# Row statistics of z by accumulating ScalarE passes in place of bn_stats

## The chip, the cores and the metric

The kernel runs on one Trainium2 chip, on 8 cores at once, each with its own share of the tokens and no traffic between them. The metric is the device time in microseconds of the slowest core. A core has TensorE (PE, matmuls), VectorE (DVE), ScalarE (ACT), GpSimd (POOL) and SyncE (SP), which starts the DMAs here. Each engine has its own queue of instructions and goes through it in order; they wait for each other through semaphores that are written out by hand in this kernel.

## What is computed

A linear-attention layer and a gated feed-forward layer, each with a residual and a layer norm behind it (post-norm). Cut to what matters:

```python
def layernorm(x, eps=1e-5):
    m = mean(x, -1); v = var(x, -1)
    return (x - m) / sqrt(v + eps)

# attention: q, k, v = x @ Wqkv.T + b; rmsnorm and rotary on q and k; relu; a linear
# attention over the sequence; out = rmsnorm(attn @ Wout.T + bout) * gout
y = layernorm(x + attention(x))

# feed-forward: xr, xk mix each token of y with the token before it
r = sigmoid(xr @ W_r.T)
k = square(relu(xk @ W_k.T))
z = y + r * (k @ W_v.T)
out = layernorm(z)
```

x is 16 x 1024 x 512, float32. A core has 2 sequences, 2048 tokens, in 16 tiles of 128 tokens x 512 channels.

## The kernel before

All matmuls are done in float32r with operands split into a high and a low part, three matmuls for each product of 128 rows (`product`, lines 383 to 394). The work goes through 33 slots. In slots 0 to 15 the q, k, v products of the tiles run, with attention 9 slots behind. From slot 16 on (`MIX_START`) the feed-forward runs in 8 blocks of two tiles (b = 0 to 7), two slots for each: the first (`not second` in the code) has the key products, the first receptance product and the end of tile 2b-1; the second has the value products and tile 2b. As attention runs 9 slots behind, its last tiles (n up to 15) are still in the slots of blocks 0 to 4: their transposes, products with the folded weights (`o_product`), norms and residuals are interleaved with the feed-forward. Blocks 5 to 7 have none.

What each engine does for z of tile t, in the order of time: TensorE's `value_product(t)`; DVE multiplies with the gate (`gated`, line 1027); POOL adds y (`z_residual`, 1242 to 1244); DVE takes `z_stats` (1033), bn_stats and bn_aggr through `row_stats` (988); POOL makes 1/sqrt(var+eps) and -mean/std (`inverse_std`, `mean_shift`, 1216 to 1228); ScalarE writes the normalised tile to `z_out` (`z_write`, 753); SP stores it.

For h = x + attention output of tile n: TensorE's `o_product(n)` onto a bias that ScalarE put into psum_o (`o_bias`, 632); ScalarE squares it with an accumulator (`o_squares`, 657); POOL `o_rms`; DVE `o_norm` (982); POOL `residual`; DVE `h_stats` (994); POOL `inverse_std`, `mean_shift`; ScalarE `y_write` (748). `q_high` on ScalarE (694) and `q_low` on DVE (977) split the transposed q of the next attention tile for TensorE.

The queues are written out by hand. In the first slot of a block:

- ScalarE (lines 843 to 857): q_high, o_bias, mixed_high twice, z_write(2b-2), key_act twice, y_write, o_squares, z_write(2b-1), gate_of(2b).
- DVE (1126 to 1142): o_norm, q_low, gated(2b-1), y_transpose, q_denominator, key_low(0), q_scale, h_stats, z_stats(2b-1), key_low(1).
- POOL: mixed_low, residual, mixed_low, z_residual(2b-1), statistics of h, statistics of z(2b-1).

In the second slot:

- ScalarE (858 to 879): q_high, before_part (a scaled copy for the mix with the token before) eight times with o_bias and two mixed_high among them, y_write, o_squares, gate_of(2b+1).
- DVE (1143 to 1171): o_norm, q_low, q_denominator, q_scale, y_transpose, mixed and gated(2b), h_stats, mixed_low, mixed, z_stats(2b).
- POOL: o_rms, token_before, residual, statistics of h, z_residual(2b), o_rms of the next slot, statistics of z(2b).

The last tile (15) is done in two halves by DVE (`last_stats`, `last_write`).

Of the kernel before, what the change touches and what calls it, by code (L numbers as in the profile page):

```python
# [31 lines left out]
P = 128  # L32
# [9 lines left out]
def need(eng, sem, count):  # L42

    if count > 0:
        eng.wait_ge(sem, count)
# [6 lines left out]
def postnorm_layer(nc, x, x_T, w_kqv, b_kqv, g_kq, w_out, b_out, g_out, w_ffn, mu_rk,  # L52
# [31 lines left out]
    def sb(name, shape, dt=F32):  # L84
        return ctx.enter_context(nc.sbuf_tensor(name, shape, dt))

    def sem(name):
        return ctx.enter_context(nc.semaphore(name))
# [21 lines left out]
    with ctx:  # L110
# [84 lines left out]
        var_eps = sb("var_eps", [P, 2, TILES])  # L195
        inv_std = sb("inv_std", [P, 2, TILES])
        shift = sb("shift", [P, 2, TILES])


        psum_q = [bank("psum_q0"), bank("psum_q1")]  # L200
# [46 lines left out]
        t_r, a_g, t_w, d_z, p_z, d_zr = (sem(n) for n in ("t_r", "a_g", "t_w", "d_z", "p_z", "d_zr"))  # L247
        d_zs, d_zm, p_zv, p_zi, p_zh, a_zo, d_zo = (
            sem(n) for n in ("d_zs", "d_zm", "p_zv", "p_zi", "p_zh", "a_zo", "d_zo"))

        def chunks(psum):
            return psum[:, :].rearrange("p (c t) -> p c t", t=P)
# [332 lines left out]
        def _(act):  # L585
# [162 lines left out]
            def y_write(n):  # L748
                act.wait_ge(p_sh, n + 1)
                need(act, p_z, n - Y_RING + 1)  # L750
                normalised(0, y[:, n % Y_RING, :], h_sum[:, n % 2, :], n, a_yw)

            def z_write(t):
                act.wait_ge(p_zh, t + 1)
                need(act, stored[t % 2], 16 * (t // 2))
                normalised(1, z_out[:, t % 2, :], z[:, t % 2, :], t, a_zo)

# [58 lines left out]
            for s in range(MIX_START, SLOTS - 1):  # L816
                n, m = attn_tile(s), tail_tile(s)
                b, second = mix_slot(s)
                if s == MIX_START:
                    o_squares(m)  # L820
                    q_high(n)
                    o_bias(n)
                    take_kv(1)
                    for i in range(KC):
                        before_part(0, i)
                    take_transposes(1)
                    mixed_high(0, 0)
                    take_sums(1)
                    mixed_high(0, 1)
                    for i in range(KC, 2 * KC):  # L830
                        before_part(0, i)
                    o_squares(n)
                    for c in range(KC):
                        fold_high(1, c)
                    mixed_high(0, 2)
                    mixed_high(0, 3)
                    for c in range(KC):
                        mix_w_high(val_hi, val_stage, val_in, a_val, c)
                    y_write(m)
                    key_act(0, 0)  # L840
                    key_act(0, 1)
                    gate_of(0)
                elif not second:
                    if n is not None:
                        q_high(n)
                        o_bias(n)
                    mixed_high(b, 2)
                    mixed_high(b, 3)
                    z_write(BT * b - 2)
                    key_act(b, 0)  # L850
                    key_act(b, 1)
                    if m is not None:
                        y_write(m)
                    if n is not None:
                        o_squares(n)
                    z_write(BT * b - 1)
                    gate_of(BT * b)
                else:
                    if n is not None:
                        q_high(n)  # L860
                    if b + 1 < BLOCKS:
                        for i in range(KC):
                            before_part(b + 1, i)
                    if n is not None:
                        o_bias(n)
                    if b + 1 < BLOCKS:
                        mixed_high(b + 1, 0)
                        for i in range(KC, KC + 2):
                            before_part(b + 1, i)
                        mixed_high(b + 1, 1)  # L870
                        for i in range(KC + 2, 2 * KC):
                            before_part(b + 1, i)
                    if m is not None:
                        y_write(m)
                    if n is not None:
                        o_squares(n)
                    gate_of(BT * b + 1)
                    if b == BLOCKS - 1:
                        z_write(BT * b)

        @block.vector
        def _(dve):
# [147 lines left out]
                need(dve, a_zo, t - 1)  # L1030
                nc.vector.tensor_tensor(z[:, t % 2, :], psum_w[t % 2][:, :], gate[:, t % 2, :], ALU.mult).then_inc(d_z, 1)  # L1031

            def z_stats(t):
                dve.wait_ge(p_z, t + 1)
                row_stats(1, z[:, t % 2, :], t, d_zs, d_zm)

            def last_stats():

                dve.wait_ge(a_g, LAST + 1)
                dve.wait_ge(a_zo, LAST - 1)  # L1040
                dve.wait_ge(d_zm, LAST)
                for h, cols in enumerate(HALVES):
                    half_z = z[:, LAST % 2, cols]
                    dve.wait_ge(t_w, LAST + 1 + h)
                    nc.vector.tensor_tensor(half_z, last_banks[h][:, cols], gate[:, LAST % 2, cols], ALU.mult) \
                        .then_inc(d_z, 1)
                    dve.wait_ge(d_z, LAST + 1 + h)
                    nc.vector.tensor_tensor(half_z, half_z, y[:, LAST % Y_RING, cols], ALU.add).then_inc(d_zr, 1)
                    dve.wait_ge(d_zr, h + 1)
                    nc.vector.bn_stats(stats[:, 1, h, :], half_z).then_inc(d_zs, 1)  # L1050
                dve.wait_ge(d_zs, LAST + 2)
                nc.vector.bn_aggr(mean_var[:, 1, LAST, :], stats[:, 1].rearrange("p h s -> p (h s)")).then_inc(d_zm, 1)

            def last_write():
# [46 lines left out]
            for s in range(MIX_START, SLOTS):  # L1101
# [21 lines left out]
                elif b == BLOCKS:  # L1123
                    last_stats()
                    last_write()
                elif not second:
                    if m is not None:
                        o_norm(m)
                    if n is not None:
                        q_low(n)  # L1130
                    gated(BT * b - 1)
                    if s - Y_LAG < TILES:
                        y_transpose(s - Y_LAG)
                    if n is not None and n + 1 < TILES:
                        q_denominator(n + 1)
                    key_low(b, 0)
                    if n is not None and n + 1 < TILES:
                        q_scale(n + 1)
                    if m is not None:
                        h_stats(m)  # L1140
                    z_stats(BT * b - 1)
                    key_low(b, 1)
                else:
                    if m is not None:
                        o_norm(m)
                    if n is not None:
                        q_low(n)
                        if n + 1 < TILES:
                            q_denominator(n + 1)
                            q_scale(n + 1)  # L1150
                    if s - Y_LAG < TILES:
                        y_transpose(s - Y_LAG)
                    if b + 1 < BLOCKS:
                        mixed(b + 1, 0)
                        mixed(b + 1, 1)
                    if n is not None:
                        gated(BT * b)
                    if b + 1 < BLOCKS:
                        mixed(b + 1, 2)
                        mixed(b + 1, 3)  # L1160
                    if m is not None:
                        h_stats(m)
                    if b + 1 < BLOCKS:
                        mixed_low(b + 1, 0)
                        mixed_low(b + 1, 1)
                    if n is None:
                        gated(BT * b)
                    if b + 1 < BLOCKS:
                        for i in range(KC, 2 * KC):
                            mixed(b + 1, i)  # L1170
                    z_stats(BT * b)

        @block.gpsimd
        def _(pool):
# [42 lines left out]
            def inverse_std(place, n, have_var, eps_added, inverted):  # L1217
# [3 lines left out]
                pool.wait_ge(eps_added, n + 1)  # L1221
                nc.gpsimd.tensor_tensor(inv_std[:, place, n:n + 1], var_eps[:, place, n:n + 1], half[:, 1:2],  # L1222
                                        ALU.pow).then_inc(inverted, 1)

            def mean_shift(place, n, inverted, done):
                pool.wait_ge(inverted, n + 1)
# [51 lines left out]
            for s in range(MIX_START, SLOTS):  # L1278
# [12 lines left out]
                    for i in range(PAIRS):  # L1291
                        mixed_low(0, i)
                elif b == BLOCKS:
                    inverse_std(1, LAST, d_zm, p_zv, p_zi)
                elif not second:
                    mixed_low(b, 0)
                    if m is not None:
# [3 lines left out]
                    if m is not None:  # L1301
                        inverse_std(0, m, d_mv, p_ve, p_is)
                        mean_shift(0, m, p_is, p_sh)
                    inverse_std(1, BT * b - 1, d_zm, p_zv, p_zi)
                    mean_shift(1, BT * b - 1, p_zi, p_zh)
                else:
                    if m is not None:
                        o_rms(m)
# [6 lines left out]
                    z_residual(BT * b)  # L1315
                    if tail_tile(s + 1) is not None:
                        o_rms(tail_tile(s + 1))
                    inverse_std(1, BT * b, d_zm, p_zv, p_zi)
                    mean_shift(1, BT * b, p_zi, p_zh)


# [53 lines left out]
```

## Time and profile before

| | |
|---|---|
| time, median of 3 runs | 377.22 us (376.41 to 378.45) |
| the profiled execution | 376.0 us |
| its span on the slowest core (core 3) | 374.2 us (372.4 to 374.2 over the cores) |
| granted TensorE clock, mean of core 3 | 0.991 |
| busy: PE / DVE / ACT / POOL | 93% / 72% / 61% / 51% |
| HBM traffic | 30.4 MB, 81 GB/s |

The profile shows one execution. Busy is the time in which an engine had an instruction running; a busy PE is not PE at its peak, as its matmuls overlap. Idle time of an engine is followed by what ended it. The span is from the first to the last instruction of a core; the device time is a little longer.

### The profile page before, as it was taken

To read this page: it belongs to the slowest core of one execution; us is meant where nothing else is said; L and a number is where in the kernel's file an instruction comes from. 1 tells how busy PE (TensorE), PEld (TensorE's weight loads), DVE (VectorE), ACT (ScalarE), POOL (GpSimd) and SP (SyncE) were. 2 spreads that over 40 slices of the span, in tenths; PEclk is the share of its full clock that TensorE was granted. 3 is DMA by queue.
4 is the path that set the end of the run, shared out by engine and by line. 5 is a ranking of instruction groups with operands and counts; after the bars stand their busy time and mean duration, and the time that the engine had idled before them with its cause. 6 is when DMAs were issued, how large, how long until landed. Compare 5 with 4: busy or idle time off the path is not lost.

```text
span 374.2 us, 6445 instructions; the slowest of 8 cores (372.4 to 374.2 us)
## 1 busy us (share of the span) xinstructions
PE 347.8 (93%) x2159; PEld 282.0 (75%) x2159; DVE 269.1 (72%) x458; ACT 227.8 (61%) x463; POOL 191.6 (51%) x293
## 2 busy tenths in 40 slices
PE   4998999999999999999699999898998998899993
PEld 3676788887688888888568896785876987797973
DVE  2487666545779788987498987987897849673844
ACT  4576655556666566653779475485565677576651
POOL 1026655442336567655834286385474585616253
PEclk9999999999999999999989999999999999999998
DMA  7986110101101221145360152342332434241011
GB/s 192 309 282 173 30 29 30 31 28 56 58 1 58 59 84 30 44 145 98 118 133 2 28 109 64 77 105 70 71 98 59 84 88 96 74 99 43 30 56 56
DMA packets 54945, 30.83 MB, mean 82 GB/s; under 512 B 35584, under 2 KB 44416, under 8 KB 54912
## 3 DMA queue, kind: packets, MB, share of 16 engines
q1 hardware_dynamic: 54912, 30.42, 29.9%
q8 instruction: 17, 0.28, 0.3%
q14 instruction: 16, 0.13, 0.2%
HBM read 22.02 MB, written 8.39 MB: 81 GB/s over the span
## 4 chain that ended last, share of the span: by engine, by line
PE 41%; DVE 21%; issue 16%; POOL 13%; ACT 8%; DVEq 0%; POOLq 0%; ACTq 0%
DVE area L1011 4%; PE psum_k L389 4%; PE psum_k L392 4%; PE psum_k L391 4%; PE psum_v L389 4%; PE psum_q L389 3%; PE psum_q L392 3%; PE psum_q L391 3%; PE psum_v L391 3%; PE psum_v L392 3%; POOL inv_std L1222 3%; DVE stats L990 3%; DVE q_prod L954 2%; POOL area L1244 2%; PE psum_o L389 2%
## 5 line engine op out<-in xcount | busy, mean ns | idle before, releaser
L1179 POOL TENSOR_TENSOR area<-area 128x256 f32<-128x256 f32 x32 | 23.0, 739 | 55.7 <-DVE area L916 55.7
L1219 POOL TENSOR_SCALAR var_eps<-mean_var 128x1 f32<-128x1 f32 x32 | 9.9, 310 | 69.2 <-DVE mean_var L992 66.8
L389 PE MATMUL psum_q<-wa_hi,key_hi 128*128 128x256 f32 x128 | 37.0, 289 | 1.0 <-DVE wa_lo L1019 1.0
L389 PE MATMUL psum_v<-wa_hi,area_r 128*128 128x512 f32 (+1 forms) x92 | 36.9, 401 | 0.0
L391 PE MATMUL psum_q<-wa_lo,key_hi 128*128 128x256 f32 x128 | 36.2, 283 | 0.0
L392 PE MATMUL psum_q<-wa_hi,key_lo 128*128 128x256 f32 x128 | 36.2, 283 | 0.0
L391 PE MATMUL psum_v<-wa_lo,area_r 128*128 128x512 f32 (+1 forms) x92 | 35.5, 386 | 0.0
L392 PE MATMUL psum_v<-wa_hi,area_r 128*128 128x512 f32 (+1 forms) x92 | 35.4, 385 | 0.0
L1011 DVE SCALAR_TENSOR_TENSOR area<-area,mu 128x256 f32<-128x256 f32 x64 | 30.6, 533 | 4.4 <-ACT area L713 4.4
L745 ACT ACTIVATE y<-h_sum,shift,inv_std 128x512 f32<-128x512 f32 x16 | 13.1, 819 | 31.7 <-POOL shift L1227 31.7
L725 ACT ACTIVATE wa_hi<-area 128x512 fp32r<-128x512 f32 x32 | 19.6, 627 | 19.6 <-DVE area L1011 19.6
L389 PE MATMUL psum_o<-fold_hi,qT_hi 128*128 128x512 f32 x64 | 25.8, 403 | 6.0 <-ACT psum_o L606 6.0
L389 PE MATMUL psum_k<-wa_hi,area_r 128*128 128x512 f32 x64 | 26.5, 414 | 5.1 <-DVE wa_lo L886 3.7
L1244 POOL TENSOR_TENSOR area<-area,y 128x512 f32<-128x512 f32 x15 | 22.8, 1517 | 14.3 <-DVE area L1031 14.3
L1214 POOL TENSOR_TENSOR h_sum<-h_sum,x_res 128x512 f32<-128x512 f32 x16 | 22.0, 1376 | 14.3 <-DVE h_sum L985 14.3
L1179 POOL TENSOR_TENSOR q_ring<-area 128x256 f32<-128x256 f32 x32 | 24.5, 786 | 9.3 <-DVE area L916 9.3
L389 PE MATMUL psum_k<-wa_hi 128*128 128x512 f32 x64 | 25.6, 400 | 3.3 <-POOL wa_lo L1255 3.3
L713 ACT ACTIVATE area<-area,mu_rest 128x256 f32<-128x256 f32 x64 | 27.9, 499 | 0.0
L985 DVE SCALAR_TENSOR_TENSOR h_sum<-psum_o,rms,gain_o 128x512 f32<-128x512 f32 x16 | 12.0, 751 | 20.3 <-POOL rms L1208 20.3
L389 PE MATMUL psum_q<-wa_hi,area_r 128*128 128x512 f32 x64 | 25.8, 403 | 0.7 <-DVE wa_lo L886 0.7
L1024 DVE TENSOR_TENSOR area_r<-area,area_r 128x512 fp32r<-128x512 f32 x16 | 17.2, 1076 | 12.7 <-ACT area L736 12.7
L389 PEld LDWEIGHTS psum_q<-wa_hi,key_hi 128*128 128x128 f32 x128 | 24.5, 191 | 1.7 <-issue 1.6
(171 smaller groups left out, 1082.5 us busy)
## 6 DMA issues: line engine op xcount, KB each, us to landing
area<-x_T SPq DMA_DIRECT2D x16, 256.0 KB, 2.8
x_res<-x SPq DMA_DIRECT2D x16, 256.0 KB, 2.8
y_mid<-y_blocks SPq DMA_DIRECT2D x64, 64.0 KB
area<-y_mid SPq DMA_DIRECT2D x64, 64.0 KB, 2.8
out<-area SPq DMA_DIRECT2D x15, 256.0 KB, 2.1
y<-w_kqv SPq DMA_DIRECT2D x8, 256.0 KB, 7.2
y<-w_ffn SPq DMA_DIRECT2D x6, 256.0 KB, 8.8
q_ring<-w_kqv SPq DMA_DIRECT2D x4, 256.0 KB, 9.6
```

Source lines behind the costliest of these rows:

```text
L389: nc.tensor.matmul(psum, lhs_hi(c), rhs_hi(c), start=(c == 0 and not onto), stop=False, skip_group_check=onto)
L391: nc.tensor.matmul(psum, lhs_hi(c), rhs_lo(c), start=False, stop=False, skip_group_check=onto)
L392: last = nc.tensor.matmul(psum, lhs_lo(c), rhs_hi(c), start=False, stop=(c == KC - 1), skip_group_check=onto)
L713: nc.scalar.activation((mix_k, mix_r)[i // KC][:, c], yT[:, b % 2, c, 0:BLK], ACT.Copy, scale=mu_rest[:, 1 - i // KC, c:c + 1]).then_inc(a ...
L725: nc.scalar.activation(hi[:, c:c + 2], mix[:, c:c + 2], ACT.Copy).then_inc(a_m, 1)
L745: nc.scalar.activation(dst, src, ACT.Identity, bias=shift[:, place, n:n + 1], scale=inv_std[:, place, n:n + 1]).then_inc(done, 1)
L985: nc.vector.scalar_tensor_tensor(out=h_sum[:, n % 2, :], in0=psum_o[:, :], scalar=rms[:, n, SO:SO + 1], in1=gain_o[:, :], op0=ALU.mult, op ...
L1011: nc.vector.scalar_tensor_tensor(out=mix, in0=yT[:, b % 2, c, 1:BLK + 1], scalar=mu[:, 1 - i // KC, c:c + 1], in1=mix, op0=ALU.mult, op1=A ...
L1024: nc.vector.tensor_tensor(uT_lo[:, 2 * i:2 * i + 2], act_u[:, i], f32(uT_hi[:, 2 * i:2 * i + 2]), ALU.subtract).then_inc(d_ul, 1)
L1179: last = nc.gpsimd.tensor_tensor(parts[0][:, :, side], parts[1][:, :, side], parts[2][:, :, 1 - side], ALU.add)
L1214: nc.gpsimd.tensor_tensor(h_sum[:, n % 2, :], h_sum[:, n % 2, :], x_res[:, n % 2, :], ALU.add) \
L1244: nc.gpsimd.tensor_tensor(z[:, t % 2, :], z[:, t % 2, :], y[:, t % Y_RING, :], ALU.add).then_inc(p_z, 1)
```

## The change

The sum of z, its mean and the squares about the mean are taken by ScalarE, for all tiles but the last: a copy with an accumulator, one scaling of the 128 sums to minus the mean, and a square with minus the mean as bias and an accumulator. `z_out` takes the full-size results of the two passes, which nobody reads. POOL makes the standard deviation from the sum of squares. `z_stats` on DVE is gone. In the first slot of a block `gate_of` goes ahead of `z_write`.

```diff
+        z_moment = sb("z_moment", [P, TILES, 3])
...
+            def z_moments(t):
+
+                act.wait_ge(p_z, t + 1)
+                need(act, stored[t % 2], 16 * (t // 2))
+                need(act, a_zo, t - 1)
+                nc.scalar.activation(z_out[:, t % 2, :], z[:, t % 2, :], ACT.Copy,
+                                     accum_out=z_moment[:, t, 0:1]).then_inc(a_zs, 1)
+                act.wait_ge(a_zs, t + 1)
+                nc.scalar.activation(z_moment[:, t, 1:2], z_moment[:, t, 0:1], ACT.Copy, scale=-1.0 / D).then_inc(a_zn, 1)
+                act.wait_ge(a_zn, t + 1)
+                nc.scalar.activation(z_out[:, t % 2, :], z[:, t % 2, :], ACT.Square, bias=z_moment[:, t, 1:2],
+                                     accum_out=z_moment[:, t, 2:3]).then_inc(a_zq, 1)
+
             def z_write(t):
                 act.wait_ge(p_zh, t + 1)
+                act.wait_ge(a_zq, t + 1)
                 need(act, stored[t % 2], 16 * (t // 2))
                 normalised(1, z_out[:, t % 2, :], z[:, t % 2, :], t, a_zo)
...
                     if n is not None:
                         o_squares(n)
+                    z_moments(BT * b - 1)
+                    gate_of(BT * b)
                     z_write(BT * b - 1)
-                    gate_of(BT * b)
                 else:
...
                     gate_of(BT * b + 1)
+                    z_moments(BT * b)
                     if b == BLOCKS - 1:
                         z_write(BT * b)
...
-            def z_stats(t):
-                dve.wait_ge(p_z, t + 1)
-                row_stats(1, z[:, t % 2, :], t, d_zs, d_zm)
...
                         h_stats(m)
-                    z_stats(BT * b - 1)
                     key_low(b, 1)
...
                         for i in range(KC, 2 * KC):
                             mixed(b + 1, i)
-                    z_stats(BT * b)
...
+            def z_inverse_std(t):
+                pool.wait_ge(a_zq, t + 1)
+                nc.gpsimd.tensor_scalar(var_eps[:, 1, t:t + 1], z_moment[:, t, 2:3], 1.0 / D, LN_EPS,
+                                        ALU.mult, ALU.add).then_inc(p_zv, 1)
+                pool.wait_ge(p_zv, t + 1)
+                nc.gpsimd.tensor_tensor(inv_std[:, 1, t:t + 1], var_eps[:, 1, t:t + 1], half[:, 1:2],
+                                        ALU.pow).then_inc(p_zi, 1)
+                pool.wait_ge(p_zi, t + 1)
+                nc.gpsimd.tensor_scalar(shift[:, 1, t:t + 1], z_moment[:, t, 1:2], inv_std[:, 1, t:t + 1], None,
+                                        ALU.mult).then_inc(p_zh, 1)
...
-                    inverse_std(1, BT * b - 1, d_zm, p_zv, p_zi)
-                    mean_shift(1, BT * b - 1, p_zi, p_zh)
+                    z_inverse_std(BT * b - 1)
...
-                    inverse_std(1, BT * b, d_zm, p_zv, p_zi)
-                    mean_shift(1, BT * b, p_zi, p_zh)
+                    z_inverse_std(BT * b)
```

The last tile keeps bn_stats; what POOL does for it becomes a function of its own (`last_inverse_std`), with the counts of its semaphores adapted.

## Rows read from the trace of the kernel before

**Rows 1.** The page: busy time of each engine, and the chain that ended last.

```profile
PE 347.8 (93%) x2159; PEld 282.0 (75%) x2159; DVE 269.1 (72%) x458; ACT 227.8 (61%) x463; POOL 191.6 (51%) x293
...
PE 41%; DVE 21%; issue 16%; POOL 13%; ACT 8%; DVEq 0%; POOLq 0%; ACTq 0%
```

**Rows 2.** Windows: stretch, length, busy us (instructions) by engine, granted clock, DMA.

```profile
core 3: us, PE busy (x) PEld busy (x) DVE busy (x) ACT busy (x) POOL busy (x), PEclk, DMA share, GB/s
...
218.90:297.60 78.70, 72.78 (x392) 59.99 (x391) 66.33 (x116) 48.11 (x97) 47.47 (x69) 1.00 0.33 81
...
186.75:189.40 2.65, 2.65 (x8) 2.02 (x7) 2.65 (x3) 1.33 (x4) 2.65 (x3) 0.50 0.55 183
```

**Rows 3.** Timeline of TensorE: start, us, instruction, idle before it and its releaser.

```profile
185.42 0.47 PE L389 MATMUL psum_o<-fold_hi,qT_hi 128*128 128x512 f32 x1 [2.81 <-ACT psum_o L606]
...
261.34 0.47 PE L389 MATMUL psum_o<-fold_hi,qT_hi 128*128 128x512 f32 x1 [1.04 <-ACT psum_o L606]
...
287.57 0.47 PE L389 MATMUL psum_o<-fold_hi,qT_hi 128*128 128x512 f32 x1 [1.06 <-ACT psum_o L606]
```

**Rows 4.** Timeline of DVE in one block: both statistics, o_norm (L985), q_low (L979).

```profile
270.50 0.69 DVE L990 BATCH_NORM_STATS2 stats<-area 128x6 f32<-128x512 f32 x1 [1.19 <-POOL area L1244]
...
271.33 0.75 DVE L985 SCALAR_TENSOR_TENSOR h_sum<-psum_o,rms,gain_o 128x512 f32<-128x512 f32 x1
272.00 0.68 DVE L979 TENSOR_TENSOR qT_lo<-psum_t,qT_hi 128x512 fp32r<-128x512 f32 x1
...
279.78 0.68 DVE L990 BATCH_NORM_STATS2 stats<-h_sum 128x6 f32<-128x512 f32 x1
...
280.59 0.67 DVE L990 BATCH_NORM_STATS2 stats<-area 128x6 f32<-128x512 f32 x1
...
284.57 0.75 DVE L985 SCALAR_TENSOR_TENSOR h_sum<-psum_o,rms,gain_o 128x512 f32<-128x512 f32 x1 [2.49 <-POOL rms L1208]
285.38 0.69 DVE L979 TENSOR_TENSOR qT_lo<-psum_t,qT_hi 128x512 fp32r<-128x512 f32 x1
```

**Rows 5.** Timeline of ScalarE there: q_high (L697), o_squares (L602), z_write (L745).

```profile
270.78 0.59 ACT L697 ACTIVATE qT_hi<-psum_t 128x512 fp32r<-128x512 f32 x1
...
282.96 0.58 ACT L602 ACTIVATE squares<-psum_o 128x512 f32<-128x512 f32 x1
283.44 0.19 ACT L602 ACTIVATION_READ_ACCUMULATOR squares<-psum_o 128x1 f32 x1
283.56 0.82 ACT L745 ACTIVATE area<-area,shift,inv_std 128x512 f32<-128x512 f32 x1
...
284.76 0.58 ACT L697 ACTIVATE qT_hi<-psum_t 128x512 fp32r<-128x512 f32 x1
```

**Rows 6.** Timeline of POOL there: rms of o, statistics of z; then a late block.

```profile
270.75 0.55 POOL L1208 TENSOR_TENSOR rms<-mean_sq,half 128x1 f32<-128x1 f32 x1
...
282.28 0.22 POOL L1219 TENSOR_SCALAR var_eps<-mean_var 128x1 f32<-128x1 f32 x1
...
283.26 0.26 POOL L1227 TENSOR_SCALAR shift<-mean_var,inv_std 128x1 f32<-128x1 f32 x1
...
283.71 0.19 POOL L1205 TENSOR_SCALAR mean_sq<-sum_sq 128x1 f32<-128x1 f32 x1 [0.19 <-ACT squares L602]
...
333.06 1.46 POOL L1244 TENSOR_TENSOR area<-area,y 128x512 f32<-128x512 f32 x1 [6.06 <-DVE area L1031]
...
336.50 0.22 POOL L1219 TENSOR_SCALAR var_eps<-mean_var 128x1 f32<-128x1 f32 x1 [1.98 <-DVE mean_var L992]
```

**Rows 7.** Groups by line: count, busy us, mean ns of one, idle before and releaser.

```profile
L990 DVE BATCH_NORM_STATS2 stats<-area 128x6 f32<-128x512 f32 x15 | 10.3, 685 | 6.5 <-POOL area L1244 6.5
...
L745 ACT ACTIVATE area<-area,shift,inv_std 128x512 f32<-128x512 f32 x15 | 12.2, 812 | 14.5 <-POOL shift L1227 14.5
L736 ACT ACTIVATE area<-area 128x512 f32<-128x512 f32 x16 | 9.8, 616 | 0.0
L678 ACT ACTIVATE kv_sums<-psum_kv 128x4 f32<-128x4 f32 x2 | 0.3, 174 | 0.0
```

More of the change, by code:

```diff
@@ L249, in postnorm_layer @@
             sem(n) for n in ("d_zs", "d_zm", "p_zv", "p_zi", "p_zh", "a_zo", "d_zo"))
+        a_zs, a_zn, a_zq = sem("a_zs"), sem("a_zn"), sem("a_zq")
         def chunks(psum):
@@ L1040, in last_stats @@
                 dve.wait_ge(a_zo, LAST - 1)
-                dve.wait_ge(d_zm, LAST)
                 for h, cols in enumerate(HALVES):
@@ L1050, in last_stats @@
                     nc.vector.bn_stats(stats[:, 1, h, :], half_z).then_inc(d_zs, 1)
-                dve.wait_ge(d_zs, LAST + 2)
+                dve.wait_ge(d_zs, 2)
                 nc.vector.bn_aggr(mean_var[:, 1, LAST, :], stats[:, 1].rearrange("p h s -> p (h s)")).then_inc(d_zm, 1)
@@ L1223, in inverse_std, with last_inverse_std @@
                                         ALU.pow).then_inc(inverted, 1)
+            def z_inverse_std(t):
[8 more added lines that the diff above has]
+                                        ALU.mult).then_inc(p_zh, 1)
+            def last_inverse_std():
+                pool.wait_ge(d_zm, 1)
+                nc.gpsimd.tensor_scalar(var_eps[:, 1, LAST:], mean_var[:, 1, LAST, 1:2], LN_EPS, None,
+                                        ALU.add).then_inc(p_zv, 1)
+                pool.wait_ge(p_zv, TILES)
+                nc.gpsimd.tensor_tensor(inv_std[:, 1, LAST:], var_eps[:, 1, LAST:], half[:, 1:2],
+                                        ALU.pow).then_inc(p_zi, 1)
             def mean_shift(place, n, inverted, done):
@@ L1293, in _ @@
                 elif b == BLOCKS:
-                    inverse_std(1, LAST, d_zm, p_zv, p_zi)
+                    last_inverse_std()
                 elif not second:
```

## The prediction, made before the change was run

> **What bounds the kernel now.** I read the page's busy shares first, then the stretches, then TensorE's gaps, and last the clock times of one block on the three smaller engines. By the page TensorE is busy 93% of the span, DVE 72%, ScalarE 61%; but the chain that ended last puts only 41% on PE and gives DVE 21% and POOL 13% [rows 1]. The change acts only in the mixing stage, so that is the stage to read. In the blocks that still carry attention tiles (218.9 to 297.6 us) DVE is busy 66.3 of 78.7 us, ScalarE 48.1, POOL 47.5 [rows 2]. TensorE has a gap there that comes back every block, 1.04 us at 261.34 and 1.06 us at 287.57, both times ended by the bias that ScalarE puts into psum_o; the two are 26.2 us apart, which is the period of a block [rows 3]. So TensorE is not what sets the pace in these blocks: it waits for something that passes through ScalarE.
>
> What that is shows in the clock times. I call a slot whose code has "not second" odd-tile slot (it finishes z of tile 2b-1) and the other one even-tile slot (z of tile 2b).
>
> - Odd-tile slot: DVE takes the statistics of h at 279.78, POOL turns them into shift (282.28 to 283.52), ScalarE writes y, squares psum_o from 282.96 and reads the sum out by 283.63, POOL starts the rms of o at 283.71, and DVE, which had been idle for 2.49 us, starts o_norm at 284.57 [rows 4 to 6].
> - Even-tile slot: the same loop once more, POOL's rms ends at 271.30 and o_norm starts at 271.33 [rows 4, 6].
>
> Between two o_norms DVE works nearly without a gap up to the statistics of h, and from there the work is handed over POOL, ScalarE, POOL, DVE, one after the other. This loop over four handovers is the bound of blocks 1 to 4; what lengthens it lengthens the kernel.
>
> **What is removed.** On DVE 15 bn_stats of 0.685 us and 15 short aggregations [rows 7]; from one start to the next such a pair takes 0.81 us (279.78 to 280.59) [rows 4]. In the loop this gives nothing. In the even-tile slot the pair stands at 270.50, after an idle wait of 1.19 us, and o_norm behind it is released by POOL at 271.30 in any case: 0.03 us at most. In the odd-tile slot it stands at 280.59, behind the statistics of h, and DVE is idle for 2.49 us before the next o_norm [rows 4]. The only thing that comes 0.8 us earlier is the second half of key_low, for which TensorE no longer waits as a chain. I count 0.
>
> **What is added: one z_moments.** First pass: ScalarE takes 0.616 us for 128x512 from SBUF to SBUF [rows 7]; the read of the accumulator starts 0.48 us into a 0.58 us pass, so 0.1 before its end, and takes 0.19 [rows 5]: 0.71. Middle step on one column: nearest row 128x4 in 0.174 us [rows 7]. Second pass with a bias from memory: the normalising pass with two such operands takes 0.812, against 0.616 with none [rows 7], so 0.10 for one: 0.81 with its read. Each pass waits for the one before it on the same engine; the trace has no such wait behind an accumulator read, the nearest is ScalarE to POOL, 0.08 us (283.63 to 283.71) [rows 5, 6], and I take 0.05 as an estimate. Sum 0.71+0.05+0.17+0.05+0.81 = 1.79 until the squares are out, and 1.69 until ScalarE can take its next instruction. The bounds are 1.4 (passes alone, nothing for reads and waits) and 2.3 (0.2 for each wait, 0.4 for the middle step).
>
> **Where it stands, odd tile.** It is queued on ScalarE behind o_squares, so it cannot use the idle time ahead of y_write. It starts at about the time when ScalarE is free, 0.07 us before the read of o_squares ends (283.56 against 283.63) [rows 5]. Then POOL has the new chain of three small operations, as long as the old one (282.28 to 283.52, 1.24) [rows 6], and it is queued ahead of o_rms, which used to start 0.08 us after the read. New start of o_rms after the read: -0.07+1.79+0.08+1.24+0.05 = 3.09. So o_norm comes 3.09-0.08 = 3.0 us later. Old o_norm to q_low was 0.81, because q_low waited for q_high; without that wait it is 0.67 (271.33 to 272.00) [rows 4], so everything behind comes 2.86 later. On ScalarE gate_of and z_write are queued between: z_write waits for POOL's shift until 3.07 after the read, takes 0.8, then q_high starts at 3.9 instead of 1.13 (284.76) [rows 5] and ends at 4.5, just ahead of o_norm's end at 4.6: no further loss.
>
> **Where it stands, even tile.** It is queued behind gate_of and ahead of the next slot's q_high, which started at 270.78 [rows 5]; z is there (its residual ends before o_rms starts). q_high moves by 1.69 to 272.47, ends 0.6 later, and q_low on DVE starts at 273.1 instead of 272.00 [rows 4]: 1.10 us later, with DVE idle meanwhile. Gated, the transposes, the denominators, key_low, q_scale and the statistics of h stand behind it on DVE, so the loop is 1.10 longer.
>
> **Sum.** One block 2.86+1.10 = 3.96; four blocks have attention tiles: 15.8 us. In the three blocks after them there is no o_rms and no q_high to hold up. There the new path replaces a wait: at 333.06 POOL adds the residual until 334.52 and then waits 1.98 us for DVE's statistics, until 336.50 [rows 6]; ScalarE would have them at 334.52+0.05+1.79, POOL goes on at 336.44. I take 0. The last tile keeps its way and z_write of tile 14 ends before the last half is written: 0. The profiled execution took 376.0 us (span 374.2, the rest lies around it), which is 1.2 below the median of the runs; 376.0+15.8 = 391.8, and on the median 377.2+15.8 = 393.0.
>
> **TensorE's cover.** With q_high 2.7 us later the bias of psum_o is too, and the gap of 1.06 becomes about 3.8. The trace has one gap near that: 2.81 us up to 185.42 [rows 3]; after it matmuls ran on for a while and then the granted clock was 0.50 (1.2 GHz) from 186.75 to 189.40 [rows 2], which costs 1.3 us of matmul work. In the new block TensorE has room for this, since DVE's q_scale, which it needs next, is late as well; I count 0 and keep the cost for a rival. The Trainium skill ("TensorE: Matmul & The Clock Gate", "Why this matters for your kernels") warns of idle gaps between bursts of matmuls as a cause of lost throughput; the gap at 185.42 agrees.
>
> **Rivals.**
> 1. The clock falls at each of the four longer gaps and nothing absorbs it: 4 x 1.3 = 5.3 more, 398.3. For it: the row at 186.75. Against: TensorE has the slack just named. 0.14.
> 2. Only the odd tile counts, as what comes 1.1 later on DVE runs into less contention with POOL: 4 x 3.0 = 12, 389. 0.13.
> 3. DVE is the bound, and its relief is a gain: 15 x 0.81 = 12.2 less, 365. It decides if o_norm and q_low are kept by DVE's own queue rather than by POOL and ScalarE. For it: 66.3 of 78.7 us busy. Against: both places where the pair stands are followed or preceded by idle time of DVE [rows 4]. The Trainium skill ("Perfetto Trace Analysis", "Optimizing Scalar/DVE Operations") says that moving work from DVE to ScalarE may help where DVE is saturated; by that rule it would be this case, but the idle times speak against it. 0.06.
> 4. The passes fit into ScalarE's idle time (30.6 us in rows 2's first stretch) and the time stays at 377. It would need z_moments ahead of y_write, where the idle time is; the code has it behind. 0.05.
>
> My forecast, both insertions in the loop, has 0.62.
>
> **Range and chances.** The bounds of z_moments move eight passes by -0.4 to +0.5: 389.8 to 397. With rival 2 below and rival 1 above, and some more for a wait that I missed, 386 to 399. About 0.5% is what a measurement of this kernel can tell from no change. Faster 0.06, same 0.05, slower 0.89.
>
> **What would show it.** Right: in the changed profile o_norm waits for POOL's rms about 6.3 us (2.49+3.0+0.81) instead of 2.49 in every odd-tile slot, POOL's var_eps waits for ScalarE's accumulator instead of DVE's mean_var, TensorE's wait for the psum_o bias grows to 3 to 4 us a block, and the blocks are 30 us apart. Right for the even tile: q_low starts 1.7 us behind o_norm. Wrong: block period within 1 us of 26.2, or z_moments outside of 1.4 to 2.3. If the late blocks (from 313 us) grow by more than 0.5 us each, I have missed that ScalarE is held up there.

## The result and the profile after

The changed kernel takes 393.16 us (median of 4 runs, 392.87 to 393.33) against 377.13 before (376.41 to 378.45): ratio 1.0419, 95% interval 1.0394 to 1.0444. That is 16.0 us more. The profiled execution took 393.2 us, its span is 391.4 us on the slowest core, the granted clock of that core 0.959.

The page first, busy shares as in [rows 1]. They moved as they should by the edit: DVE 12 us less, ScalarE 25 us more, POOL as before. These shares do not say why the kernel became slower.

```profile
PE 355.4 (91%) x2159; PEld 289.1 (74%) x2159; DVE 257.3 (66%) x428; ACT 252.7 (65%) x538; POOL 190.5 (49%) x293
```

The three kinds of z_moments instruction, from the groups by line (count, busy us, mean ns of one, idle before):

```profile
L765 ACT ACTIVATE area<-area,z_moment 128x512 f32<-128x512 f32 x15 | 10.9, 727 | 0.5
L760 ACT ACTIVATE area<-area 128x512 f32<-128x512 f32 x15 | 9.4, 625 | 3.4 <-POOL area L1274 3.4
L763 ACT ACTIVATE z_moment<-z_moment 128x1 f32<-128x1 f32 x15 | 3.1, 205 | 0.5
...
L760 ACT ACTIVATION_READ_ACCUMULATOR area<-area 128x1 f32 x15 | 2.9, 192 | 0.0
```

Now one block in the clock times, DVE first; L1003 is o_norm, L997 q_low, L972 the first step of q_denominator, L1008 bn_stats of h. Compare [rows 4]. An o_norm and the q_low behind it stand first in a slot of DVE's queue; as in the prediction, they are counted here with the slot before, whose handover releases them.

```profile
280.73 0.75 DVE L1003 SCALAR_TENSOR_TENSOR h_sum<-psum_o,rms,gain_o 128x512 f32<-128x512 f32 x1 [2.02 <-POOL rms L1219]
282.50 0.69 DVE L997 TENSOR_TENSOR qT_lo<-psum_t,qT_hi 128x512 fp32r<-128x512 f32 x1 [1.01 <-ACT qT_hi L699]
...
284.33 1.11 DVE L972 SCALAR_TENSOR_TENSOR q_prod<-q_ring,k_sum 128x512 f32<-128x512 f32 x1
...
290.03 0.68 DVE L1008 BATCH_NORM_STATS2 stats<-h_sum 128x6 f32<-128x512 f32 x1
...
297.89 0.75 DVE L1003 SCALAR_TENSOR_TENSOR h_sum<-psum_o,rms,gain_o 128x512 f32<-128x512 f32 x1 [6.38 <-POOL rms L1219]
298.56 0.68 DVE L997 TENSOR_TENSOR qT_lo<-psum_t,qT_hi 128x512 fp32r<-128x512 f32 x1
```

o_norm now waits 6.38 us for POOL in the odd-tile slot (2.49 before), and q_low waits 1.01 us for ScalarE's q_high in the even-tile slot (no wait before). From 280.73 to the next o_norm of that kind it is 30.1 us instead of 26.2. ScalarE and POOL in the odd-tile slot, the counterpart of [rows 5] and [rows 6]: the read of o_squares ends at 294.03, then come the passes, gate_of (L743), POOL's chain for z from 295.82, and o_rms only at 297.02.

```profile
293.84 0.19 ACT L604 ACTIVATION_READ_ACCUMULATOR squares<-psum_o 128x1 f32 x1
293.93 0.62 ACT L760 ACTIVATE area<-area 128x512 f32<-128x512 f32 x1
294.46 0.19 ACT L760 ACTIVATION_READ_ACCUMULATOR area<-area 128x1 f32 x1
294.68 0.21 ACT L763 ACTIVATE z_moment<-z_moment 128x1 f32<-128x1 f32 x1
294.92 0.72 ACT L765 ACTIVATE area<-area,z_moment 128x512 f32<-128x512 f32 x1
295.55 0.19 ACT L765 ACTIVATION_READ_ACCUMULATOR area<-area,z_moment 128x1 f32 x1
295.64 0.58 ACT L743 ACTIVATE area<-psum_k 128x512 f32<-128x512 f32 x1
...
297.81 0.58 ACT L699 ACTIVATE qT_hi<-psum_t 128x512 fp32r<-128x512 f32 x1
```

POOL in the same slot (L1230 var_eps of h, L1238 and L1244 of z, L1216 o_rms):

```profile
291.01 0.57 POOL L1230 TENSOR_SCALAR var_eps<-mean_var 128x1 f32<-128x1 f32 x1 [1.46 <-DVE mean_var L1010]
...
295.82 0.19 POOL L1238 TENSOR_SCALAR var_eps<-z_moment 128x1 f32<-128x1 f32 x1 [3.21 <-ACT area L765]
...
296.75 0.31 POOL L1244 TENSOR_SCALAR shift<-z_moment,inv_std 128x1 f32<-128x1 f32 x1
297.02 0.19 POOL L1216 TENSOR_SCALAR mean_sq<-sum_sq 128x1 f32<-128x1 f32 x1
```

TensorE, the counterpart of [rows 3]: its gap at the psum_o bias is 4.3 to 4.4 us in blocks 1 to 3, and its wait for q_scale (L472) is still there later in the block. Its timeline:

```profile
270.49 0.56 PE L391 MATMUL psum_o<-fold_hi,qT_hi 128*128 128x512 f32 x1 [4.32 <-ACT psum_o L608]
...
290.16 0.66 PE L472 MATMUL psum_t<-ident,q_scaled 128*128 128x128 f32 x4 [0.59 <-DVE q_scaled L991]
...
300.62 0.47 PE L391 MATMUL psum_o<-fold_hi,qT_hi 128*128 128x512 f32 x1 [4.34 <-ACT psum_o L608]
```

Behind the gap the granted clock is low and then back at full, as the windows show (length, busy us by engine, PEclk, DMA):

```profile
270.50:272.00 1.50, 1.50 (x4) 1.21 (x5) 1.40 (x4) 0.00 (x0) 0.00 (x0) 0.58 0.08 23
272.00:276.00 4.00, 4.00 (x14) 3.17 (x14) 3.97 (x10) 2.23 (x5) 0.00 (x0) 0.73 0.13 36
276.00:279.00 3.00, 3.00 (x20) 2.64 (x19) 2.71 (x6) 1.20 (x3) 2.78 (x4) 1.00 0.59 112
```

Where the 16 us are: from the o_norm ahead of block 1's odd tile to the one three blocks on it was 218.90 to 297.56, 78.7 us, and is 220.52 to 310.88, 90.4 us, 11.7 more (3.9 a block). The odd-tile slot of block 4, up to o_norm at 309.12 before and 326.17 after, adds 3.7. From there to the end it was 65.1 and is 65.2 us. Together 15.6; the profiled cores also differ by 1.6 us ahead of the mixing stage, where nothing was changed. These three stretches are alike on all eight cores of a trace, within 0.4 us (90.2 to 90.4 us for the three blocks after the change); what differs from core to core is the time ahead of them.

### The profile page after: what moved, and what is told of

The parts are those of the page before. It is cut to its first block and busy times, and to the rows that moved or that the text cites. A ratio compares the mean times of both kernels' runs of the same rounds, so it can differ in the third digit from the quotient of the medians.

```text
span 391.4 us, 6490 instructions; the slowest of 8 cores (388.9 to 391.4 us)
## 1 busy us (share of the span) xinstructions
PE 355.4 (91%) x2159; PEld 289.1 (74%) x2159; DVE 257.3 (66%) x428; ACT 252.7 (65%) x538; POOL 190.5 (49%) x293
## 5 line engine op out<-in xcount | busy, mean ns | idle before, releaser
L391 PE MATMUL psum_o<-fold_hi,qT_hi 128*128 128x512 f32 x64 | 27.3, 426 | 15.9 <-ACT psum_o L608 15.9
L1003 DVE SCALAR_TENSOR_TENSOR h_sum<-psum_o,rms,gain_o 128x512 f32<-128x512 f32 x16 | 12.0, 751 | 43.9 <-POOL rms L1219 43.9
L391 PE MATMUL psum_q<-wa_hi,key_hi 128*128 128x256 f32 x128 | 37.8, 295 | 2.2 <-DVE wa_lo L1037 2.2
L391 PE MATMUL psum_v<-wa_hi,area_r 128*128 128x512 f32 (+1 forms) x92 | 37.4, 407 | 0.0
L394 PE MATMUL psum_v<-wa_hi,area_r 128*128 128x512 f32 (+1 forms) x92 | 35.9, 391 | 0.0
L1029 DVE SCALAR_TENSOR_TENSOR area<-area,mu 128x256 f32<-128x256 f32 x64 | 30.6, 535 | 4.6 <-ACT area L715 4.6
L1230 POOL TENSOR_SCALAR var_eps<-mean_var 128x1 f32<-128x1 f32 x16 | 6.7, 419 | 55.0 <-DVE mean_var L1010 54.9
L391 PEld LDWEIGHTS psum_o<-fold_hi,qT_hi 128*128 128x128 f32 x64 | 13.1, 205 | 19.9 <-issue 14.3
L391 PEld LDWEIGHTS psum_q<-wa_hi,key_hi 128*128 128x128 f32 x128 | 25.3, 198 | 2.9 <-issue 2.8
```

Of the source, the lines that this page charges most:

```text
L391: nc.tensor.matmul(psum, lhs_hi(c), rhs_hi(c), start=(c == 0 and not onto), stop=False, skip_group_check=onto)
L394: last = nc.tensor.matmul(psum, lhs_lo(c), rhs_hi(c), start=False, stop=(c == KC - 1), skip_group_check=onto)
L1003: nc.vector.scalar_tensor_tensor(out=h_sum[:, n % 2, :], in0=psum_o[:, :], scalar=rms[:, n, SO:SO + 1], in1=gain_o[:, :], op0=ALU.mult, op ...
L1029: nc.vector.scalar_tensor_tensor(out=mix, in0=yT[:, b % 2, c, 1:BLK + 1], scalar=mu[:, 1 - i // KC, c:c + 1], in1=mix, op0=ALU.mult, op1=A ...
```

## The experiments

The theory was the one on record: both insertions lengthen a loop over DVE, POOL and ScalarE, and what DVE is spared gives nothing. Against it stood that only the odd tile counts, that the falling clock carries part of the loss, that the cost is that of the passes wherever they stand, and that DVE's relief is worth something once they are out of the way. The kernels ran on more than one chip, on which the kernel before took between 376.7 and 380.5 us; so ratios to the runs of before on the same chip are compared, and the distance from one o_norm to the next of its kind in the trace, which says more than the total. It is 26.22 us before and 30.1 after.

**Even tiles alone.** The odd ones go back to DVE. Cut to the main lines:

```diff
+    BY_ACT = [t for t in range(LAST) if t % 2 == 0]
+    BY_DVE = [t for t in range(LAST) if t not in BY_ACT]
...
             def z_moments(t):
+                if t not in BY_ACT:
+                    return
...
+            def z_stats(t):
+                if t in BY_DVE:
+                    dve.wait_ge(p_z, t + 1)
...
+                    nc.vector.bn_stats(stats[:, 1, 0, :], z[:, t % 2, :]).then_inc(d_zs, 1)
...
+                    nc.vector.bn_aggr(mean_var[:, 1, t, :], stats[:, 1, 0, :]).then_inc(d_zm, 1)
```

> Only the even tiles (0, 2, .., 14) have their statistics by ScalarE; the odd ones go back to bn_stats. Theory (both insertions lengthen the loop, DVE's relief is worth nothing): 4 blocks x 1.10 = 4.4 over before, 381.5 us, blocks 27.3 us apart, q_low 1.77 us behind o_norm in the even-tile slot, o_norm's wait in the odd-tile slot as before (2.5 us). Rival 'only the odd tile counts': 377. Rival 'the fall of the clock carries part of the loss': 381.5 too, as TensorE's gap stays near 1 us here.

Measured: ratio 1.0064 (1.003 to 1.0098), blocks 27.03 us apart, so 0.81 a block and not 1.10. q_low starts 1.75 us behind o_norm, as foreseen, and o_norm's wait in the odd-tile slot is 2.50. What gives 0.28 back is q_prod, the next long DVE instruction: it takes 1.10 us here and 1.38 in the same place before. It has two operands in SBUF, and POOL's first mixed_low (wa_lo) is running when it starts. In both kernels q_prod ends 0.55 us behind that instruction, whenever it started (281.54 and 280.99 here, 275.20 and 274.66 before). And mixed_low comes only 0.81 us later than it did, 2.84 us behind o_norm against 2.03, as ScalarE, on whose mixed_high it waits, had 0.75 us of idle time ahead of o_bias. So DVE is late by POOL's 0.81 and not by q_low's 1.08. DVE and POOL in this kernel:

```profile
278.60 0.69 DVE L1003 TENSOR_TENSOR qT_lo<-psum_t,qT_hi 128x512 fp32r<-128x512 f32 x1 [1.00 <-ACT qT_hi L701]
...
280.44 1.10 DVE L978 SCALAR_TENSOR_TENSOR q_prod<-q_ring,k_sum 128x512 f32<-128x512 f32 x1
...
279.69 1.30 POOL L1312 TENSOR_TENSOR wa_lo<-area,wa_hi 128x512 fp32r<-128x512 f32 x1 [0.28 <-ACT wa_hi L729]
```

The kernel before, whose o_norm starts at 271.33 [rows 4]:

```profile
273.82 1.38 DVE L954 SCALAR_TENSOR_TENSOR q_prod<-q_ring,k_sum 128x512 f32<-128x512 f32 x1
...
273.36 1.30 POOL L1255 TENSOR_TENSOR wa_lo<-area,wa_hi 128x512 fp32r<-128x512 f32 x1 [0.61 <-ACT wa_hi L725]
...
272.12 0.60 ACT L606 ACTIVATE psum_o<-bias_o 128x512 f32<-128x512 f32 x1 [0.75 <-DVE h_sum L985]
```

**Odd tiles alone.** The same edit with tiles 1, 3, .., 13 by ScalarE.

> Only the odd tiles have their statistics by ScalarE; the even ones go back to bn_stats. Theory: 4 x 2.86 = 11.4 over before, 388.5 us, blocks 29.1 us apart; together with the kernel of even tiles alone the two losses add up to that of the change (16.0). Rival 'only the odd tile counts': 393. Rival 'the clock carries part of it': the losses of the two kernels add up to clearly less or more than 16, since the long gaps come only with the odd tile and their cost depends on what TensorE has left.

Measured: ratio 1.0289 (1.0255 to 1.0324), blocks 29.25 us apart, 3.03 a block instead of 2.86. 0.81 and 3.03 make 3.84 of the 3.9 of the whole change: in the loop the two insertions add up. The whole times do so less well: 0.64 and 2.89 make 3.53%, against 4.19% for the change. In the traces, from the o_norm ahead of block 1's odd tile to the end, it is 2.6 and 12.0 us against 15.5; 0.7 of the missing 0.9 lies behind the loop, where the kernel with the even tiles alone takes 64.4 us to the end and the kernel before 65.1. The time ahead of the mixing stage, where nothing was changed, spreads by up to 7 us over the cores and chips of these traces, and whole times hold it, too. From 250 to 330 us the granted clock of the slowest core is 1.00 in the kernel with the even tiles alone and 0.83 to 0.89 in this one (three stretches of 26 or 27 us), so a share of the loss that goes with the clock would be in the odd tile's 3.03, and that is explained by the loop's own waits (below).

**POOL's order.** In the changed kernel o_rms of the next slot goes ahead of the odd tile's statistics.

```diff
                         mean_shift(0, m, p_is, p_sh)
+                    if tail_tile(s + 1) is not None:
+                        o_rms(tail_tile(s + 1))
                     z_inverse_std(BT * b - 1)
                 else:
-                    if m is not None:
+                    if m is not None and b == 0:
                         o_rms(m)
```

> The change with one move on POOL: o_rms of the next slot goes ahead of the odd tile's statistics. Theory: o_norm starts at its old time (0.9 us behind the accumulator read of o_squares), but q_low waits for q_high, which still stands behind z_write on ScalarE and ends 4.5 us behind that read; 4 x 0.1 are gained, 392.8. Rival 'POOL's queue alone carries the odd tile's cost': 393.2 - 4 x 2.86 = 381.8.

Measured: ratio 1.0282 (1.0253 to 1.0311), blocks 29.26 us apart: 0.86 gained a block, where 0.1 was expected and 2.86 by the rival. Most of the odd tile's cost stays, as q_low does wait for q_high (2.69 us in the first line below). The gain that I had not foreseen is in the second line: q_prod takes 0.68 us there, against 1.38 in the changed kernel, because o_norm is done early and POOL's residual is over before q_prod starts.

```profile
298.07 0.69 DVE L997 TENSOR_TENSOR qT_lo<-psum_t,qT_hi 128x512 fp32r<-128x512 f32 x1 [2.69 <-ACT qT_hi L699]
298.68 0.68 DVE L972 SCALAR_TENSOR_TENSOR q_prod<-q_ring,k_sum 128x512 f32<-128x512 f32 x1
```

**POOL's and ScalarE's order.** As above, and q_high of the next slot ahead of z_write.

```diff
                     gate_of(BT * b)
+                    if attn_tile(s + 1) is not None:
+                        q_high(attn_tile(s + 1))
                     z_write(BT * b - 1)
```

> The change with two moves: o_rms of the next slot ahead of the odd tile's statistics on POOL, and q_high of the next slot ahead of z_write on ScalarE. Theory: q_high then waits for z_moments and gate_of alone and q_low starts 1.0 us later than before instead of 2.9; POOL's residual meets q_prod again (0.7 us): blocks about 28.1 us apart, 1.9 to 2.2% over before. Rival 'z_write and POOL's chain are not what q_low waits for': blocks 29.3 as with POOL's order alone.

Measured: ratio 1.024 (1.0209 to 1.0271), blocks 28.50 us apart. The second queue matters too: 0.8 a block comes from letting q_high past z_write, where 1.2 was expected. q_low comes 1.7 us earlier than with POOL's order alone (6.70 us behind the statistics of h instead of 8.38, its wait for q_high 1.00 instead of 2.69), where 1.9 was expected; and q_prod meets POOL's residual again and takes 1.53 us for 0.68, 0.85 more, where 0.7 was expected.

```profile
292.63 0.69 DVE L999 TENSOR_TENSOR qT_lo<-psum_t,qT_hi 128x512 fp32r<-128x512 f32 x1 [1.00 <-ACT qT_hi L699]
293.24 1.53 DVE L974 SCALAR_TENSOR_TENSOR q_prod<-q_ring,k_sum 128x512 f32<-128x512 f32 x1
```

**Odd tile ahead of y_write.** The same passes as in the change, in the place where ScalarE is idle.

```diff
+                    z_moments(BT * b - 1)
                     if m is not None:
                         y_write(m)
                     if n is not None:
                         o_squares(n)
-                    z_moments(BT * b - 1)
                     gate_of(BT * b)
```

> The change with the odd tile's z_moments moved ahead of y_write, into the 4.6 us in which ScalarE is idle there. Theory: the odd tile then costs nothing and the even one 4 x 1.10, 381.5 us. Rival 'ScalarE has become too full for the passes anywhere': 388 or more. Rival 'the cost is that of the passes themselves, not of their place': 393.

Measured: ratio 1.01 (1.006 to 1.014), blocks 27.21 us apart. So it is the place in the queue that costs and not the passes: of the odd tile's 3.03 us 0.18 is left (27.21 against 27.03 with the odd tiles on DVE). The 0.18 comes from what was taken off DVE: POOL's three steps for h take 1.60 us instead of 1.44. var_eps takes 0.57 instead of 0.22, since the second half of key_low, two operands from SBUF, now runs beside it instead of behind z's bn_stats; shift, beside which key_low ran before, takes 0.27 instead of 0.46. DVE in this kernel:

```profile
284.93 0.68 DVE L1008 BATCH_NORM_STATS2 stats<-h_sum 128x6 f32<-128x512 f32 x1
...
285.74 0.67 DVE L1042 TENSOR_TENSOR area_r<-area,area_r 128x512 fp32r<-128x512 f32 x1
```

And POOL beside it:

```profile
285.91 0.57 POOL L1230 TENSOR_SCALAR var_eps<-mean_var 128x1 f32<-128x1 f32 x1 [1.46 <-DVE mean_var L1010]
```

POOL's first and last step for h in the kernel before:

```profile
280.76 0.22 POOL L1219 TENSOR_SCALAR var_eps<-mean_var 128x1 f32<-128x1 f32 x1 [1.46 <-DVE mean_var L992]
...
281.74 0.46 POOL L1227 TENSOR_SCALAR shift<-mean_var,inv_std 128x1 f32<-128x1 f32 x1
```

**Both tiles ahead of y_write.** The odd tile's move is that of the experiment above, and the even tile's z_moments go ahead of y_write in the same way. For the even tile POOL must add the residual earlier, too; this part of the edit:

```diff
                     if m is not None:
                         residual(m)
+                    z_residual(BT * b)
+                    if m is not None:
                         inverse_std(0, m, d_mv, p_ve, p_is)
                         mean_shift(0, m, p_is, p_sh)
-                    z_residual(BT * b)
+                    z_inverse_std(BT * b)
                     if tail_tile(s + 1) is not None:
                         o_rms(tail_tile(s + 1))
-                    z_inverse_std(BT * b)
```

> The change with both tiles' z_moments moved ahead of y_write into idle time of ScalarE (for the even tile POOL's z_residual goes ahead of h's standard deviation, too, and its statistics of z ahead of the next o_rms). Theory: neither passes in the loop any more; what is left is POOL's var_eps meeting DVE's key_low (0.16 us a block, seen where the odd tile alone was moved) and up to 0.4 us a block where z_residual meets DVE's mixed: blocks 26.2 to 26.9 us apart, 0 to 0.7% over before. Rival 'the cost is that of the passes, not of their place': blocks near 30, 4% over before. Rival 'DVE's relief is a gain once the passes are out of the way': blocks below 25.5, faster than before by 1% or more.

Measured: ratio 1.0148 (1.0117 to 1.0179), blocks 27.48 us apart, outside of what I expected. ScalarE is no longer late: q_low follows o_norm after 0.67 us, without a wait. But the way there costs as much as was gained: the two mixed (L1029) beside POOL's z_residual take 1.91 us for what takes 0.87, and the statistics of h stand behind them.

```profile
269.51 1.91 DVE L1029 SCALAR_TENSOR_TENSOR area<-area,mu 128x256 f32<-128x256 f32 x2
271.35 0.68 DVE L1008 BATCH_NORM_STATS2 stats<-h_sum 128x6 f32<-128x512 f32 x1
```

**The loop without ScalarE passes.** The kernel before, with the statistics of h (two DVE instructions) moved in the odd-tile slot.

```diff
+                    if m is not None:
+                        h_stats(m)
                     if n is not None and n + 1 < TILES:
                         q_scale(n + 1)
-                    if m is not None:
-                        h_stats(m)
```

> The kernel before with one move on DVE in the odd-tile slot: the statistics of h go ahead of q_scale. It tests the loop itself, with no ScalarE pass in it. Theory (the loop through DVE's statistics of h, POOL, ScalarE, POOL sets the pace): POOL's var_eps starts where z_residual ends, 1.4 us earlier than before, blocks 24.8 to 25.2 us apart, 1.0 to 1.5% faster than before. Rival 'TensorE sets the pace': q_scale is 0.8 us later, TensorE's transposes wait for it, and the time stays or grows by up to 0.8%.

Measured: ratio 0.9914 (0.9884 to 0.9944), blocks 25.43 us apart, where 24.8 to 25.2 was expected. The statistics of h come earlier in the slot and the block is 0.8 us shorter, though TensorE gets nothing earlier: q_scale starts 0.8 us later but ends where it did, 8.5 us behind o_norm, as it takes 0.96 us instead of 1.78, and TensorE waits 0.60 us for it as before. So the loop sets the pace in the kernel before, not TensorE; what a late q_scale would cost is not shown, as it was not late. The gain is less than expected because POOL's three steps for h now take 2.00 us instead of 1.44: var_eps runs beside q_scale (0.55 us instead of 0.22) and shift beside the second half of key_low (0.70 instead of 0.46).

```profile
278.45 0.96 DVE L973 SCALAR_TENSOR_TENSOR q_scaled<-q_ring,den 128x512 f32<-128x512 f32 x1
...
278.95 0.55 POOL L1219 TENSOR_SCALAR var_eps<-mean_var 128x1 f32<-128x1 f32 x1
...
280.25 0.70 POOL L1227 TENSOR_SCALAR shift<-mean_var,inv_std 128x1 f32<-128x1 f32 x1
```

**Both together.**

> The two edits before together: both z_moments in ScalarE's idle time, and the statistics of h ahead of q_scale. Theory: the odd tile's z_moments now end 0.2 us behind the point at which y_write could start, so a little less is gained than by the move of the statistics of h alone: blocks 24.9 to 25.9 us apart, 0.5 to 1.3% faster than before. Rival 'DVE's relief is a gain once the statistics of h come early': faster than the kernel before with that move alone by over 0.5%.

Measured: ratio 1.0039 (1.0021 to 1.0057), blocks 26.37 us apart, where 24.9 to 25.9 was expected, and a little slower than before where faster was expected. The even tile costs 1.07 here (o_norm to o_norm in that half 14.06 us, 12.99 before) and 1.05 in the kernel with both ahead, by the same meeting of z_residual and mixed, which the expectation did not have. The other half takes 12.31 us, against 12.42 with the move of h's statistics alone: no sign of a gain from DVE's relief beyond 0.1 us.

**The form that costs nothing.** Odd tiles alone by ScalarE, ahead of y_write, and the statistics of h ahead of q_scale.

> Only the odd tiles by ScalarE, their z_moments ahead of y_write, the even ones by bn_stats, and the statistics of h ahead of q_scale: the form of the change that should cost nothing, on top of the move that shortened the loop of the kernel before. Theory (DVE's relief is worth nothing, since DVE's statistics of z stand behind the handover to POOL): from o_norm of one even-tile slot to the next 25.3 us, against 25.43 with the move alone, about 0.9% faster than before and not to be told from the move alone. Rival 'DVE's relief is a gain once the passes are out of the way': blocks below 24.7 us, 1.5% faster or more.

Measured: ratio 0.9926 (0.9902 to 0.995), blocks 25.30 us apart. With seven of the fifteen tiles off DVE at no cost elsewhere the kernel is not to be told by its time from the one that only moves the statistics of h. So DVE's relief in the odd-tile slot is worth 0.13 us a block at most, and the rows put that down to who runs beside whom: POOL's three steps for h take 1.85 us here and 2.00 there.

This form and the move of h's statistics alone both beat the kernel before and the change; the move alone is the smaller edit.

## Why the prediction came out as it did

Forecast 393.0 us, measured 393.16; forecast range 386 to 399. That the sum is so near is luck in part, as two of its terms missed in opposite directions.

- *POOL's rows in the loop.* A misreading: the steps from 282.28 to 283.52 belong to z. Those of h run from 280.76 to 282.20, and y_write follows at 282.24. The sum uses the 1.24 us only as the length of z's chain, so no term hangs on it.
- *The loop is the bound of blocks 1 to 4, not TensorE.* It holds. The move of h's statistics shortens the block with no change on TensorE's side, and moving passes out of the loop gives their time back.
- *DVE's relief gives nothing.* In the odd-tile slot it is slightly worse: 0.18 a block, as key_low slides beside POOL's var_eps of h. I had named key_low as the one thing that comes earlier and did not ask what it would run beside. In the even-tile slot it holds: o_norm starts 0.94 us behind the read of o_squares in the changed kernel (279.79 to 280.73), 0.93 before.
- *z_moments 1.79 us, 1.69 until ScalarE is free.* In the rows above 293.93 to 295.74 and to 295.64, 1.81 and 1.71.
- *Odd tile 2.86.* Measured 3.03. o_norm comes 3.86 us behind the read of o_squares (294.03 to 297.89), before 0.94 (283.63 to 284.57): 2.9, where 3.0 was foreseen. The 0.14 that q_low gains by not waiting is there too, but q_prod behind it takes 1.38 us instead of 1.25 and eats it, and POOL's steps for h add 0.16.
- *Even tile 1.10.* Measured 0.81. The delay of q_low is as predicted (1.77 us behind o_norm), but the term took everything behind it as moved unchanged. q_prod became 0.28 shorter, as its end hangs on POOL's mixed_low, which came 0.81 later. This is the step that failed: durations of DVE instructions with two SBUF operands, and of POOL's beside them, are no constants here, they hang on who runs beside whom. What rival 2 names, less contention for what comes later, is there, but only as these 0.28; that only the odd tile counts is not so.
- *Late blocks 0.* 65.1 and 65.2 us. The counterpart of the row at 336.50 [rows 6], below, waits 1.93 us, against 1.98. At the other tile of these blocks the wait grew from 1.46 to 2.2 us, at no cost in time.

```profile
353.80 0.19 POOL L1238 TENSOR_SCALAR var_eps<-z_moment 128x1 f32<-128x1 f32 x1 [1.93 <-ACT area L765]
```

- *TensorE's cover.* Predicted four gaps of 3.8, measured three of 4.3 to 4.4 (block 4 has one of 2.16, in another place). The clock fell behind each of the three, to 1.2 GHz for some 3 us (granted clock 0.50, 0.58 and 0.52 over a stretch of 1.5 to 3 us), and the block did not become longer for it: TensorE still waits 0.59 us for q_scale later in the block, as before (the line below is of the kernel before). The cores of this one execution show the same: between 250 and 277 us the granted clock was 0.94 on core 1 and 0.79 on core 3, and from o_norm to o_norm it was 30.12 us on both. The loop's own waits account for the whole (2.9 of o_norm, 1.1 of q_low, less 0.1 for q_low's gain and what contention changed, for 3.9 a block). So rival 1 falls. The Trainium skill's warning of idle gaps between bursts of matmuls ("TensorE: Matmul & The Clock Gate", "Why this matters for your kernels") agrees with the trace on the clock; the time is set elsewhere here.

```profile
279.91 0.66 PE L470 MATMUL psum_t<-ident,q_scaled 128*128 128x128 f32 x4 [0.59 <-DVE q_scaled L973]
```

Core 1 and then core 3 of the changed kernel, columns as in [rows 2]:

```profile
250.00:277.00 27.00, 22.08 (x106) 17.87 (x105) 18.69 (x30) 17.55 (x39) 13.02 (x20) 0.94 0.26 68
...
250.00:277.00 27.00, 23.94 (x103) 19.69 (x102) 19.64 (x33) 16.23 (x34) 14.31 (x21) 0.79 0.25 68
```

- *Rival 3, relief of a saturated DVE.* DVE was the busiest of the three small engines in these blocks and still the advice of the Trainium skill ("Perfetto Trace Analysis", "Optimizing Scalar/DVE Operations") that work may be moved off a saturated DVE did not pay: the moved instructions stood in front of an idle time. With the passes in ScalarE's idle time the rival had its best chance, and the block did not fall below that of the move alone by more than 0.13 us.
- *Rival 4, ScalarE's idle time.* The place ahead of y_write that it asks for is that of the kernel with the odd tile ahead; there the odd tile costs 0.18 us a block and not 3.03.

What stays open: no run had TensorE's clock held up while the gap was kept, so that the clock costs nothing rests on the waits and on the cores whose clocks differ. And why the blocks behind the loop are 0.7 us shorter with the even tiles alone, but not with both, is not shown.

## What to carry to other kernels

An engine that is 84% busy can still have its work in front of an idle wait; look at what stands behind the instruction that you move, and at what is queued behind the place to which you move it. Passes inserted in an in-order queue ahead of a handover cost their length less the slack of what waits for them, and add every chain that they hold up in another queue: here 1.7 us of passes and POOL's 1.24 made 2.9 for the odd tile, and 1.7 us made 0.8 for the even one. The odd tile's passes some instructions earlier, where ScalarE idles, cost 0.18; the even tile's did not become cheaper there, since POOL's residual had to be moved, too. When a move changes who runs beside whom on DVE and POOL, price it with the durations of both pairings, from rows where they overlap and rows where they don't, and ask when the other one ends.

## What the runs showed of the hardware

One and the same DVE instruction with two SBUF operands, 128x512, took 0.68, 1.10, 1.25, 1.38 and 1.53 us in these kernels (q_prod): 0.68 with no POOL instruction beside it, and otherwise until 0.55 us behind the end of the POOL instruction that was running when it started (q_prod and that one end at 281.54 and 280.99 with the even tiles alone, at 287.24 and 286.69 before, at 300.54 and 299.99 after, at 294.77 and 294.22 with POOL's and ScalarE's order changed). A pair of 128x256 mixes took 0.87 or 1.91, and a POOL operation on 128x1 0.22 or 0.57, depending on what ran beside it. The Trainium skill ("SBUF — State Buffer", "Who interferes with whom") says that a DVE instruction with two SBUF inputs contends with a POOL instruction that reads SBUF, and that the order in which they are issued decides which of them waits; these pairs agree. An accumulating ScalarE pass over 128x512 took 0.53 us (copy) or 0.63 us (square with a bias from memory) until its read started, and the read 0.19; a dependent instruction on the same engine began 0.03 us after it.
